# Order of TensorE's work in one slot of a fused attention block: channel weighting ahead of the convolution's last matmuls, the network's first layer behind four matmuls

### Which function is being tuned?

```python
xn   = (x - mean_c) / sqrt(var_c + 1e-6)                 # over channels, each pixel
# windows of 8 x 8 pixels, each on its own
qkv  = conv3x3_depthwise(qkv_w @ xn + qkv_b, dw_w) + dw_b # zero padding inside a window
q, k, v = split(qkv)                                      # 6 heads of 16 channels
q, k = q / |q|, k / |k|                                   # over the 64 pixels
attn_ch = softmax(q @ k.T * temperature)                  # 16 x 16 channels
attn_sp = softmax(q.T @ k + rel_bias)                     # 64 x 64 pixels
x    = x + proj_w @ (attn_ch @ v @ attn_sp) + proj_b
t    = tokens(x)                                          # 96 numbers a pixel
h    = relu(qlinear(layernorm(t), W1, b1))                # 384 hidden, fp8 operands, fp16 sums
x    = t + qlinear(h, W2, b2)
```

### Which lines change?

On TensorE `weigh_channels(m)` moves ahead of `conv(c, 0, 9, 11)`, so that the three last matmuls of the convolution's first half stand between the channel weighting and the spatial scores. `hidden_layer(g)` moves behind the first two steps (four matmuls) of the convolution's second half, and the next piece is steps 2 and 3, with `turn_attended` behind it, where it was behind steps 0 to 2. On ScalarE `attended(m)` moves ahead of the two passes over the first half's result. Only the order in the full slots changes; nothing is added or left out.

```diff
@@ scalar, full slots @@
+                if live(m):
+                    attended(m)
                 if live(c):
                     after(act, "cva", c)
                     evacuate(c, 0, qv_sb, "qv")
                     square(c, 0, "qsq", "qss")
-                if live(m):
-                    attended(m)
                 if live(s):
                     spatial_exps(s)
                     channel_exp(s)
@@ tensor, full slots @@
                     to_channels(conv_ps[1][0:C, :], xn[0]).then_inc(done["xps1"], 1)
+                if live(m):
+                    weigh_channels(m)
                 if live(c):
                     conv(c, 0, 9, 11)
-                if live(m):
-                    weigh_channels(m)
                 if live(s):
                     after(pe, "f16", f)
                     spatial_scores(s)
@@
                     project(m)
                 if live(a):
                     after(pe, "xh_lo", a)
+                if live(c):
+                    conv(c, 1, 0, 1)
                 if live(g):
                     hidden_layer(g)
                 if live(c):
-                    conv(c, 1, 0, 2)
+                    conv(c, 1, 2, 3)
                 if live(m):
                     turn_attended(m)
                 if live(c):
-                    conv(c, 1, 3, 8)
+                    conv(c, 1, 4, 8)
                 if live(s):
                     turn_v(s)
```

### What does the profiler show before the change?

One profiled execution on the slowest core, in us unless ns is written; L12 is line 12 of the kernel. 1 busy time (PEld: TensorE's weight loads), 2 busy tenths in 40 slices (PEclk: granted clock), 3 DMA queues, 4 the chain that ended last, 5 costly groups with the idle time before them and its releaser, 6 DMA issues.

```text
span 1213.1 us, 59026 instructions; the slowest of 8 cores (1206.3 to 1213.1 us)
## 1 busy us (share of the span) xinstructions
PE 1126.8 (93%) x22406; PEld 727.7 (60%) x22406; DVE 920.0 (76%) x3020; ACT 893.1 (74%) x1744; POOL 423.7 (35%) x521
## 2 busy tenths in 40 slices
PE   1899999999999999999999999999999999999754
PEld 0456666666666666666666666666666666666431
DVE  5377878887878788878788887888788878787551
ACT  1347787778877887788778877877878788778544
POOL 2123333433333333333333333343434333433311
PEclk9999999999999999999999999999999999999755
DMA  6122222222222322232222222222322232222100
GB/s 145 41 70 58 74 74 65 64 74 75 54 73 73 76 59 69 72 75 57 71 73 70 60 73 74 74 55 71 76 71 56 71 76 68 61 59 64 36 21 20
DMA packets 127161, 80.32 MB, mean 66 GB/s; under 512 B 87265, under 2 KB 110017, under 8 KB 126785
## 3 DMA queue, kind: packets, MB, share of 16 engines
q1 hardware_dynamic: 125746, 75.63, 25.0%
q10 hardware_dynamic: 1136, 0.92, 0.3%
HBM read 27.25 MB, written 12.58 MB: 33 GB/s over the span
## 4 chain that ended last, share of the span: by engine, by line
PE 84%; ACT 6%; issue 4%; SPq 2%; DVE 2%; DMA 2%; POOL 0%; ACTq 0%; POOLq 0%; DVEq 0%
PE conv_ps L1035 17%; PE conv_ps L1036 17%; PE conv_ps L1038 6%; PE conv_ps L1059 6%; PE wide_ps L1081 6%; PE conv_ps L1133 6%; PE wide_ps L1095 5%; PE turn_ps L1066 4%; PE wide_ps L1158 4%; ACT p_sp L412 4%; PE wide_ps L1182 3%; PE turn_ps L1109 3%; PE conv_ps L1072 2%; PE conv_ps L1066 2%; PE conv_ps L1147 2%
## 5 line engine op out<-in xcount | busy, mean ns | idle before, releaser
L1035 PE MATMUL conv_ps<-xa,conv_a 128*128 128x448 f16 (+2 forms) x1152 | 400.1, 347 | 1.6 <-DVE xb L637 1.4
L1036 PE MATMUL conv_ps<-xb,conv_b 128*128 128x448 f16 (+2 forms) x1152 | 399.2, 346 | 0.0
L978 POOL TENSOR_TENSOR p_sp<-p_sp,rel_exp 128x512 f32<-128x512 f32 x192 | 238.7, 1270 | 250.1 <-ACT p_sp L412 250.1
L967 POOL TENSOR_SCALAR xn<-xp,ln_r,ln_nb 128x96 f32<-128x96 f32 x256 | 107.6, 435 | 344.3 <-DVE ln_nb L631 344.3
L1035 PEld LDWEIGHTS conv_ps<-xa,conv_a 128*128 128x128 f16 x1152 | 112.5, 98 | 95.2 <-issue 4.2
L1036 PEld LDWEIGHTS conv_ps<-xb,conv_b 128*128 128x128 f16 x1152 | 113.1, 98 | 87.4 <-issue 2.6
L987 POOL TENSOR_TENSOR o_sb<-x,fb 96x512 f32<-96x512 f32 x64 | 73.9, 1155 | 191.3 <-DVE fb L857 191.3
L371 ACT ACTIVATE xn<-x_pix,ln_nb,ln_r 128x96 fp8e5<-128x96 f32 x256 | 98.5, 455 | 44.4 <-DVE ln_nb L631 44.4
L469 ACT ACTIVATE hq<-hb 128x1536 fp8e5<-128x1536 f16 x64 | 95.0, 1484 | 38.1 <-DVE hb L810 38.1
L412 ACT ACTIVATE p_sp<-wide_ps 128x512 f32<-128x512 f32 x192 | 100.8, 598 | 22.2 <-PE wide_ps L1081 22.2
L816 DVE TENSOR_REDUCE z_sp<-p_sp 128x24 f32<-128x1536 f32 x64 | 112.2, 1753 | 3.7 <-POOL p_sp L978 2.5
(11 more groups left out here) (113 smaller groups left out, 2242.7 us busy)
## 6 DMA issues: line engine op xcount, KB each, us to landing
xp<-x_pix SPq DMA_DIRECT2D x64, 192.0 KB, 3.4
kx<-kn SPq DMA_DIRECT2D x384, 32.0 KB, 2.1
xc<-x_chan SPq DMA_DIRECT2D x64, 192.0 KB, 2.8
out<-o_sb SPq DMA_DIRECT2D x64, 192.0 KB, 2.7
v_sb<-qv_sb SPq DMA_DIRECT2D x64, 64.0 KB
v_sb<-v_sb SPq DMA_DIRECT2D x256, 16.0 KB
v_sb<-kv_sb SPq DMA_DIRECT2D x64, 64.0 KB
xr<-xa SPq DMA_DIRECT2D x128, 28.0 KB, 1.9
```

The source lines that it names most:

```text
L967: nc.gpsimd.tensor_scalar(xn[0][:, j, :], xp[:, u % XB, j, :], ln_r[:, 0, j:j + 1], ln_nb[:, 0, j:j + 1], ALU.mult, ALU.add).then_inc(done ...
L978: nc.gpsimd.tensor_tensor(weights, weights, table.unsqueeze(1).to_broadcast([128, NW // 2, 2 * NP]), ALU.mult).then_inc(done["pb"], 1)
L1035: mm(dst, conv_a[:, dy + 1, cols(dx)], shifted(xa), start=(k == 0), stop=False)
L1036: mm(dst, conv_b[:, dy + 1, cols(dx)], shifted(xb), start=False, stop=False)
```

### What were the times without the change?

| | |
|---|---|
| time, median of 3 runs | 1214.32 us (1213.08 to 1293.63) |
| the profiled execution's own time | 1214.72 us |
| its span, slowest core (cores: 1206.3 to 1213.1) | 1213.1 us |
| PE busy | 1126.8 us (93%) |
| PEld busy | 727.7 us (60%) |
| DVE busy | 920.0 us (76%) |
| ACT busy | 893.1 us (74%) |
| POOL busy | 423.7 us (35%) |
| chain that ended last | PE 84%, ACT 6%, issue 4% |

### What was predicted before the run?

TensorE, which hardly rests in 64 slots of about 17.3 us, was taken to set the time. -0.3 + 0.35 + 0.1 was put at +0.1 us a slot, +6 to +10 us: 1220 us, 8 in 10 between 1202 and 1236.

### Did it help?

The kernel now needs 1.7% more time.

The changed kernel took 1235.78 us (median of 6 runs), the kernel before 1214.99 us beside it: ratio 1.0166, 95% interval 1.0142 to 1.019. The change makes the kernel slower by 1.7%, some 20 us, inside the range that was given and the way that was forecast, but two to three times the 6 to 10 us of the sum. In some executions the cores of one die show a lower granted clock and take longer (the longest of the six took 1293.63 us before and 1269.11 us changed); ratios and intervals leave these out, and of the swap with att_sb evicted late only the two executions without it are given.

A forecast was written before the change was run, and what follows sets the result against it.

The forecast's parts named there:

- the sum: Per slot: -0.3 us gained, +0.35 us wait for vn, +0.1 us tile switch; +0.1 us times 64, +6 to +10 us.
- The gain: First network layer behind four convolution matmuls: wait for exponentials and refill covered, up to 0.3 us a slot, some 20 us.
- the wait for the spatial exponentials: TensorE's wait in front of the first network layer: 8.5 us in 50 waits, 0.17 us each, to be covered.
- the refill: Cost of TensorE's stop at the first layer: three matmuls take 0.81 us instead of 0.66, about 0.15 us.
- The switch of tiles: Convolution's last matmuls between blocks of small tiles: first one behind them takes 0.32 us instead of 0.22, +0.1 us a slot.
- The wait for vn: New TensorE wait in front of the weighting of v, 0.3 to 0.45 us in every slot.
- later end: The first layer ends about 0.82 - 0.15 = 0.65 us later, with h behind it.
- earlier arrival: TensorE reaches the weighting of v up to 0.3 us earlier.
- slack: Room between the end of vn on VectorE and the start of the weighting of v, 0.5 to 0.6 us.
- the earlier att_sb frees nothing: Evicting att_sb earlier on ScalarE gains nothing, since the projection hardly waits for it.
- The other side: The vn chain has more give or the tile switch is free; 0.3 us stay won, ending near 1197 us.

### Why was the prediction right in direction and short in size?

**The main cause.** The network's first layer, moved behind four convolution matmuls, ends later in the slot. Its sums leave through ScalarE (the h eviction) and then a nearly gapless VectorE chain to vn, the scaled values on which the next slot's weighting of v waits. That wait grew from 4.0 us in 3 times to 32.9 us in 61. With this move alone the kernel took 1225.7 us (ratio 1.0089) and had the same wait, 33.2 us; in the changed kernel with the layer behind two matmuls instead of four, 1221.3 us and 10.5 us of it. With 0.8 us cut from the VectorE chain (half of each spatial sum left out) the changed kernel took 1196.4 us, with the wait gone but for 3.5 us, while the same cut took only 0.5% from the kernel before. With that room the changed order wins: 17.16 us a slot against 17.32 us. So it is the want of room on the vn chain that makes the changed order slow.

**The gain had the right size.** I had said that the wait for the spatial exponentials (0.17 us) and the refill of the stopped pipeline (0.15 us) come back, 0.3 us a slot. The stretch from the projection to the next slot's conv2 (TensorE's first work of a slot) fell from 6.46 to 6.13 us, 0.33 us. I had read the refill from the layer's three matmuls, 0.81 us in the profile's chain where 0.66 would do. In the timeline the layer takes 0.81 us in both kernels; the saving lies in front of it, where the projection is followed by the next matmul group after 0.86 us instead of 1.19 us. The Trainium skill, page "Perfetto Trace Analysis", section "Tensor Engine Instruction (MATMUL, LD_WEIGHTS)", says that a matmul's end in the profile is an estimate, not an observation. By that, the refill had to be read from the distance of starts and not from idle time, and here it was no part of the 8.5 us listed as waiting.

**The switch of tiles had the right size.** I had added 0.1 us a slot for convolution matmuls that follow small tiles, from one that took 0.32 us in the chain instead of 0.22. From the matmuls ahead of the convolution's last three to the end of the spatial scores, the same work takes 3.29 us in the new order and 3.19 us in the old one. By starts the convolution's matmuls take no longer (0.70 against 0.69 us); the small tiles start later when a full-size matmul stands in front of them.

**The wait for vn was mis-sized, and this is the step that failed.** The sum used 0.35 us of new wait a slot, and the stretch in front of the weighting grew by 0.52 us. I had it as 0.65 us of later end, plus up to 0.3 us of earlier arrival, less 0.5 to 0.6 us of slack. The means over the slots from 400 to 900 us, by starts, give other terms:

| us | before | changed | layer behind two | changed, half sums |
|---|---|---|---|---|
| projection to h eviction | 2.10 | 2.59 | 2.23 | 2.59 |
| h eviction to weighting of v | 8.16 | 7.89 | 7.97 | 7.34 |

The slack was the term that was wrong by most. I read it from the end of vn to the start of the weighting. But when the weighting really waits, 0.25 us still pass between the end of vn and its first matmul, and that part of the gap was never free. From start to start the path takes 8.16 us before and 7.89 us where it is bound: the slack was 0.27 us, half of what I took. The later end was too large as well, 0.49 us instead of 0.65 (2.59 - 2.10). The layer had already been waiting for the exponentials in its old place, and I took only the refill off the four matmuls' 0.82 us and not this wait. The earlier arrival was as said, 0.33 us. So 0.49 + 0.33 - 0.27 = 0.55 us, where 0.52 us were measured. For the layer behind two matmuls the same working gives 0.13 + 0.30 - 0.19 = 0.24 us, which is what that stretch grew by. The two errors pull against each other: with the right slack and the old later end the sum would have been too high. That it came out only 0.17 us short is in part luck.

**The rounding made it smaller still.** -0.3 + 0.35 + 0.1 is 0.15, and I wrote 0.1. With 0.52 in the sum it is 0.3 us a slot, times 62 some 19 us. The means of the slots give 0.28 us, 17 us; the rest lies in the first and last slots (some 3 us, by all cores' traces).

**That the earlier att_sb frees nothing was half the story.** In the new order it is needed: with the swap on TensorE alone, att_sb still evicted late, the kernel took 1254 us, and with the early eviction 1228.5 us. I had also not seen that the swap delays the convolution's first half, behind which ScalarE takes qv, the squares and then the exponentials. With the swap and the early eviction, but the layer in its old place, the wait for the exponentials grew from 8.5 to 16.8 us. In the changed kernel the four matmuls hide this. So the parts cost 14 and 11 us apart and 20 together, and of the swap's 14 us only the 6 us of the tile switch are left in the changed kernel, against 0.52 us a slot for vn.

**The other side** that I named, the gain staying won near 1197 us, had the condition that the vn chain has more give or the switch of tiles is free. Neither held. The kernel with the vn chain shortened by 0.8 us took 1196.4 us, but the same number is in part chance: the same cut took 7 us from the old order too, and with it the new order was ahead by 0.16 us a slot, not 0.3, as the tile switch is still paid.

### What carries over to other kernels?

Work that is moved behind other work to cover one wait starts its own consumers later: before moving it, follow its output through the other engines to the place where the same engine needs it again, and subtract the whole shift, with what the covered wait brings forward, from the slack there. Read that slack between two starts, against a place in a trace where the handover is really bound, since a part of the gap between one engine's end and the next one's start is never free (0.25 us of 0.5 to 0.6 here). Take a wait that the moved work already had off the distance by which it moves. Then try the smaller dose: two matmuls gave back 0.30 us of the 0.33 us, with 0.24 us of new wait instead of 0.52. The layer behind two matmuls without the swap was not run, so whether this move can win here stays open.

### What did the runs show that I had not expected?

- A block of small tiles starts late behind a full-size matmul, by 0.1 us, in either place. The channel weighting's 32-row tiles start 0.20 us behind the start of the last 128-column fp32 matmul, where a full-size convolution matmul starts 0.11 us behind it. Behind the convolution's last 448-column matmul small tiles start after 0.28 us, where the next full-size one starts after 0.19 us. The other way costs nothing that shows by starts: 0.15 us from the last small tile to a full-size matmul, 0.14 us to the next block of small ones.
- A stop of TensorE in front of the first layer cost 0.33 us a slot, twice the 0.17 us that the profile lists as waiting.
- A handover from VectorE's vn to TensorE's first small matmul takes 0.25 us when TensorE is waiting for it; from the modelled end of the last layer matmul to ScalarE's eviction it is 0.10 us.
- A swap of two neighbouring blocks on TensorE, with nothing added, cost 40 us (1213 to 1254 us) when ScalarE's order was left as it was.
